# Negated scores, a bias for eight small exponentials, and another order of pieces in a two-stage transformer tower

## The chip, the cores and the metric

The program runs on one core of one Trainium2 chip. The metric is the device time of one execution in microseconds (us), the median of the runs. Five engines work from queues of their own: TensorE (PE, with its weight loads PEld), VectorE (DVE), ScalarE (ACT), GpSimd (POOL) and SyncE (SP), which issues the DMAs. Each works through its queue in order and waits on semaphores for the others.

## What is computed

The reference is a tower over 128 sequences of 128 tokens: a convolutional tokenizer with residual layer norms, an attention whose scores decay with distance, a mixture of experts, a windowed attention and a routed MLP. The change touches only the attention of the first part:

```python
scores = jnp.einsum('bhqd,bhkd->bhqk', q, k) / jnp.sqrt(jnp.float32(dk))
p_ = jax.nn.softmax(jnp.where(mask, scores, -1e+32), axis=-1) * mask
distcum = jnp.cumsum(p_, axis=-1)
disttotal = p_.sum(-1, keepdims=True)
dist = jax.lax.stop_gradient(jnp.sqrt(jnp.clip((disttotal - distcum) * pos, 0.0)))
total_effect = jnp.clip(jnp.exp(dist * gamma), 1e-05, 100000.0)
scores = jnp.where(mask, scores * total_effect, -1e+32)
p = jax.nn.softmax(scores, axis=-1)
```

There are two softmaxes a pair of sequences, each with the maximum of its row taken off before the exponential.

## The kernel before

`tower` runs two stages one after the other with a barrier between them: `token_attention_stage` (tokenizer and first attention) and `layer_stage` (the rest), which the change leaves alone. The first stage goes over 64 pairs of sequences. A pair passes through some 70 small pieces (a convolution, a layer norm, a transposition, ...), each on one engine, and each signals a semaphore with the piece's name in the table `s`.

The stage is pipelined by hand. Each engine has a `body(t, par, live)` with its pieces in a fixed order, and `each_pair` calls it for t = 0, 1, ...: the first iterations written out, then a loop of four iterations a turn (`eng.Fori`), then the last iterations, in which only old pairs are left. A piece under `live(d)` works in iteration t on pair t - d. So d is its offset, and the largest d the depth of the pipeline. `after(engine, s[name], n)` waits until a piece has been done n times, `freed` until a PSUM bank's last reader is done. An engine that waits holds up all pieces behind it in its list.

TensorE's order before, with offsets: low 5, V 6, conv3 first half 2, turned2 9, hid_turned 5, conv3 second half 2, out 11, K 5, Q 5, PV 9, res_turned 3, a_turned 10, conv2 first part 1, S 5, projected 3, conv2 second part 1, turned0 8, x_turned 4, conv1 first part 0, turned1 8, conv1 second part 0 (lines 715 to 858). `low` is a convolution over tokens, `S` the scores, `turned0` to `turned2` transpose the probabilities, `PV` multiplies them with V.

The pieces of the softmaxes: ScalarE copies the scores from PSUM to `Ss`, 128 x 1536 (line 684). The first 512 columns are the first query half (8 heads x 64 keys), the other 1024 the second (8 heads x 128 keys). VectorE takes the row maximum of each head (`max1`, line 540), GpSimd subtracts it from both parts into `E1` (`x1`, line 390), ScalarE takes one exponential over all 1536 columns (`e1`, line 612). VectorE sums from the right with a scan (line 470) and multiplies with the distances (`dist1`, line 491), GpSimd multiplies with the reciprocal of the sum (`d_ready`, line 374), ScalarE takes logarithm, square root and the decay (`ln_d`, `exp_d`, `eff`, lines 687, 707, 596), VectorE multiplies with the scores (`s2`, line 494) and takes the maximum again (`max2`, line 559), GpSimd subtracts (`x2`, line 395), and ScalarE takes the exponential into `Pp` (`p_ready`, line 646). Other pieces that are named below: `resn`/`normed3` (line 360), `cd1` and `cd2` (differences of neighbouring inputs, lines 385 and 369), `xh` (line 380) and `h_kept` (line 365) on GpSimd; `KT` (line 651), `PT0` (line 695), `rstd5` (line 609), `resT`, `xT`, `rc2` on ScalarE; `hid` (line 460), `normed1` (line 476), `scaled1` (line 465), `scaled2` (line 575), `normed2` (line 423) on VectorE.

Of the kernel before, what the change touches and what calls it, by code (L numbers as in the profile page):

```python
# [141 lines left out]
def token_attention_stage(st, c):  # L142
# [29 lines left out]
    s0 = sb("s0", [128, 3, 2, J])  # L172
    s1 = sb("s1", [128, 3, 2, J])
    s2 = sb("s2", [128, 2, 2, J])
# [165 lines left out]
    with nc.Block() as block:  # L340
        @block.sync
        def _(sp):

            def body(t, par, live):
                if live(0) and not (isinstance(t, int) and t >= PAIRS):
                    after(sp, s["scaled0"], t - 1)
                    sp.dma_start(xin[:, par % 2], a["x"][bass.ds(2 * t, 2)].rearrange("g t k -> t g k")).then_inc(x_loaded[par % 2], 16)
            each_pair(sp, 0, body, 4, 16)

        @block.gpsimd  # L350
        def _(pool):
# [3 lines left out]
            def body(t, par, live):  # L355
                if live(3):
# [6 lines left out]
                if live(4):  # L363
                    after(pool, s["h_tok"], t - 3)
                    pool.tensor_tensor(h_all[:, bass.ds(t - 4, 1)].rearrange("p u s d -> p (u s) d"), hcur[:, (par - 4) % 2], unit[:], ALU.mult).then_inc(s["h_kept"], 1)
                if live(1):
                    after(pool, s["normed1"], t)
                    after(pool, s["conv2"], t - 2)
                    pool.tensor_tensor(cd2[:, (par - 1) % 2], cin2[:, (par - 1) % 2, 0:3:2], cin2[:, (par - 1) % 2, 1].unsqueeze(1).to_broadcast([128, 2, 2, J + 4]), ALU.subtract).then_inc(s["cd2"], 1)
                if live(6):  # L370
                    after(pool, s["dist1"], t - 5)
                    after(pool, s["recip1"], t - 5)
                    for k, (e, n) in enumerate(zip(parts(Dd[:, (par - 6) % 2]), (HALF, T))):
                        i = pool.tensor_tensor(e, e, spread(rT[:, (par - 6) % 2, 8 * k:8 * k + 8], n), ALU.mult)  # L374
                    i.then_inc(s["d_ready"], 1)
                if live(4):
                    after(pool, s["x_turned"], t - 4)
                    counted(pool, xh_n, ready, s["var4"], s["rstd4"])
                    for k in range(2):
                        i = pool.tensor_scalar(xh[:, k, 0:D], hcur[:, (par - 4) % 2, k], amv[:, (par - 4) % 2, k, 0:1], arstd[:, (par - 4) % 2, k:k + 1], ALU.subtract, ALU.mult)  # L380
                    i.then_inc(s["xh"], 1)
                if live(0):
                    after(pool, s["normed0"], t + 1)
                    after(pool, s["conv1"], t - 1)
                    pool.tensor_tensor(cd1[:, par % 2], cin1[:, par % 2, 0:3:2], cin1[:, par % 2, 1].unsqueeze(1).to_broadcast([128, 2, 2, J + 4]), ALU.subtract).then_inc(s["cd1"], 1)
# [6 lines left out]
                if live(7):  # L392
                    after(pool, s["max2"], t - 6)
                    for k, (e, n) in enumerate(zip(parts(Dd[:, (par - 7) % 2]), (HALF, T))):
                        i = pool.tensor_tensor(e, e, spread(mx[:, (par - 7) % 2, 1, 8 * k:8 * k + 8], n), ALU.subtract)  # L395
                    i.then_inc(s["x2"], 1)
            each_pair(pool, 7, body, 4, 16)

        @block.vector
        def _(dve):  # L400
# [5 lines left out]
            def body(t, par, live):  # L406
# [11 lines left out]
                if live(2):  # L418
                    after(dve, s["scaled2"], t - 1)
                    after(dve, s["rstd2"], t - 1)  # L420
                    after(dve, s["conv3"], t - 3)
                    for g in range(2):
                        i = dve.scalar_tensor_tensor(out=cin3[:, (par - 2) % 2, :, g, 2:2 + J], in0=s2[:, :, g], scalar=rstd[:, 2, (par - 2) % 2, g:g + 1],  # L423
                                                     in1=ln1[:, 1], op0=ALU.mult, op1=ALU.add)
                    i.then_inc(s["normed2"], 1)
                if live(0):
                    after(dve, s["var0"], t + 1)
                    for g in range(2):
                        i = dve.scalar_tensor_tensor(out=s0[:, :, g], in0=xin[:, par % 2].rearrange("p g (j w) -> p w g j", w=3)[:, :, g], scalar=mv[:, 0, par % 2, g, 0:1],
                                                     in1=ln0[:, 0], op0=ALU.subtract, op1=ALU.mult)  # L430
# [1159 lines left out]
```

## Time and profile before

| | |
|---|---|
| median of 3 runs | 2996.69 us (2995.72 to 2998.16) |
| profiled execution, its own time | 3001.54 us |
| its span, first to last instruction | 2999.7 us |
| busy: PE, PEld, DVE, ACT, POOL | 2782.0 (93%), 2464.9 (82%), 2429.2 (81%), 1843.9 (61%), 1599.7 (53%) us |
| first stage, first matmul of conv1 to the end | 36.7 to 1882.8 us |
| mean granted clock of TensorE | 0.92 |

The profile shows one execution. Busy time leaves out waiting and the handling of semaphores. The granted clock of TensorE is given as a share of full speed: 1.00 is 2.4 GHz, 0.50 is 1.2 GHz, and a value between them is the mean of a stretch that has both.

### The profile page before, as it was taken

How to read it: one execution, taken by the hardware profiler on the slowest of the kernel's cores; microseconds unless marked ns; L12 is line 12 of the kernel's file. 1: busy time of each engine (PE TensorE's matmuls, PEld its weight loads, DVE VectorE, ACT ScalarE, POOL GpSimd, SP SyncE). 2: the span in 40 equal slices, each digit the busy share in tenths (PEclk: the TensorE clock that was granted, in tenths of full speed). 3: DMA queues.
4: the chain of work that ended last, by engine and by line, in shares of the span. 5: the costliest groups of instructions: out<-in, count | busy, mean ns of one | idle time of the engine just before them, and what ended most of it. 6: DMA issues, size and time to landing. Idle time of an engine off the chain costs nothing. (4 is left out here: it accounts for less than half of the span.)

```text
span 2999.7 us, 75874 instructions
## 1 busy us (share of the span) xinstructions
PE 2782.0 (93%) x25744; PEld 2464.9 (82%) x25808; DVE 2429.2 (81%) x7464; ACT 1843.9 (61%) x4357; POOL 1599.7 (53%) x2012
## 2 busy tenths in 40 slices
PE   4989999999999999999999987489999999999998
PEld 4878999988998998999899966378777777777786
DVE  3679999999999998998999974278877787777884
ACT  1356666666666666656666664267776777776773
POOL 1356665566656655655665573245545545545442
PEclk9999999999999999999999975589999999999997
DMA  2000000000000000000000000100000000000000
GB/s 88 12 9 9 7 10 10 9 7 10 9 9 7 9 9 10 7 9 9 9 7 9 1 1 1 38 4 14 15 12 13 14 11 14 14 11 14 11 14 18
DMA packets 51761, 37.14 MB, mean 12 GB/s; under 512 B 23574, under 2 KB 50456, under 8 KB 51352
## 3 DMA queue, kind: packets, MB, share of 16 engines
q1 hardware_dynamic: 51480, 33.40, 4.3%
q8 instruction: 176, 2.88, 0.4%
q14 instruction: 105, 0.86, 0.1%
HBM read 29.18 MB, written 4.19 MB: 11 GB/s over the span
## 5 line engine op out<-in xcount | busy, mean ns | idle before, releaser
L360 POOL TENSOR_SCALAR ta_resn<-ta_y,ta_mv_t,ta_rstd_t 128x128 f32<-128x128 f32 x128 | 151.0, 1188 | 564.2 <-ACT ta_rstd_t L637 564.2
L374 POOL TENSOR_TENSOR ta_Dd<-ta_Dd,ta_rT 128x512 f32<-128x512 f32 (+1 forms) x128 | 260.5, 2054 | 13.1 <-DVE ta_Dd L491 13.1
L390 POOL TENSOR_TENSOR ta_E<-ta_Ss,ta_mx 128x512 f32<-128x512 f32 (+1 forms) x128 | 185.5, 1471 | 127.0 <-DVE ta_mx L540 127.0
L470 DVE TENSOR_TENSOR_SCAN ta_R<-ta_cont,ta_E 128x1536 f32<-128x1536 f32 x64 | 216.4, 3382 | 6.0 <-ACT ta_E L612 6.0
L1031 POOL TENSOR_SCALAR ly_tok<-ly_hcur,ly_mv,ly_rstd 128x64 f32<-128x64 f32 x128 | 78.3, 622 | 244.3 <-ACT ly_rstd L1264 244.3
L844 PE MATMUL psum<-ta_cin,ta_w 128*128 128x256 f32 x640 | 193.8, 384 | 10.9 <-DVE ta_cin L515 10.9
L395 POOL TENSOR_TENSOR ta_Dd<-ta_Dd,ta_mx 128x512 f32<-128x512 f32 (+1 forms) x128 | 188.3, 1492 | 12.2 <-DVE ta_mx L559 12.2
L684 ACT ACTIVATE ta_Ss<-psum 128x1536 f32<-128x1536 f32 x64 | 92.9, 1451 | 151.4 <-PE psum L814 151.4
L737 PE MATMUL psum<-ta_cin,ta_w 128*128 128x128 f32 x1280 | 169.3, 289 | 2.5 <-DVE ta_cin L423 2.5
L737 PEld LDWEIGHTS psum<-ta_cin,ta_w 128*128 128x128 f32 x1280 | 157.4, 201 | 6.8 <-DVE ta_cin L423 2.7
L826 PE MATMUL psum<-ta_cd,ta_w 128*128 128x128 f32 x1280 | 158.4, 278 | 0.0
L575 DVE SCALAR_TENSOR_TENSOR ta_s<-ta_y,ta_mv_t,ta_ln 128x128 f32<-128x128 f32 x128 | 155.8, 1256 | 2.3
L1379 PE MATMUL psum<-ly_tokT,ly_w 128*128 128x256 f32 x512 | 147.7, 439 | 6.6 <-DVE ly_G L1107 5.9
L751 PE MATMUL psum<-ta_cin,ta_w 128*128 128x128 f32 x1280 | 153.4, 274 | 0.0
L826 PEld LDWEIGHTS psum<-ta_cd,ta_w 128*128 128x128 f32 x1280 | 149.9, 193 | 0.0
L751 PEld LDWEIGHTS psum<-ta_cin,ta_w 128*128 128x128 f32 x1280 | 147.9, 191 | 0.0
L1048 POOL TENSOR_SCALAR ly_x<-ly_hA,ly_mv,ly_rstd 128x64 f32<-128x64 f32 x128 | 74.6, 595 | 125.5 <-ACT ly_rstd L1314 125.5
L779 PE MATMUL psum<-ta_V,ta_PTH 128*128 128x18 f32 x1024 | 140.6, 282 | 0.0
L494 DVE SCALAR_TENSOR_TENSOR ta_Dd<-ta_Dd,ta_Ss 128x1536 f32<-128x1536 f32 x64 | 138.7, 2168 | 0.0
L1388 PE MATMUL psum<-ly_w,ly_G 128*128 128x64 f32 x1024 | 137.7, 278 | 0.0
L540 DVE TENSOR_REDUCE ta_mx<-ta_Ss 128x8 f32<-128x512 f32 (+1 forms) x128 | 115.8, 946 | 26.8 <-ACT ta_Ss L684 26.5
L845 PEld LDWEIGHTS psum<-ta_cin,ta_w 128*128 128x128 f32 x640 | 122.0, 191 | 18.7
(303 smaller groups left out, 9084.5 us busy)
## 6 DMA issues: line engine op xcount, KB each, us to landing
ta_xin<-in_x_dram SPq DMA_DIRECT2D x64, 192.0 KB, 2.6
ly_wsel<-in_r_wr_dram SPq DMA_DIRECT2D x64, 129.0 KB, 2.1
out_dram<-ly_fin SPq DMA_DIRECT2D x128, 32.0 KB, 2.0
ta_w<-in_w_dram SPq DMA_DIRECT2D x1, 1280.0 KB
ta_w<-in_w_dram SPq DMA_DIRECT2D x1, 960.0 KB
ta_posg<-in_c_pos_dram SPq DMA_DIRECT2D x1, 768.0 KB
ta_cont<-in_c_cont_dram SPq DMA_DIRECT2D x1, 768.0 KB
ta_w<-in_w_dram SPq DMA_DIRECT2D x1, 640.0 KB
```

Of the source, the lines that this page charges most:

```text
L360: i = pool.tensor_scalar(resn[:, (par - 3) % 2, g], y3[:, (par - 3) % 2, g].rearrange("p h j -> p (h j)"), mv[:, 3, (par - 3) % 2, g, 0:1] ...
L374: i = pool.tensor_tensor(e, e, spread(rT[:, (par - 6) % 2, 8 * k:8 * k + 8], n), ALU.mult)
L390: i = pool.tensor_tensor(e, x, spread(mx[:, (par - 5) % 2, 0, 8 * k:8 * k + 8], n), ALU.subtract)
L395: i = pool.tensor_tensor(e, e, spread(mx[:, (par - 7) % 2, 1, 8 * k:8 * k + 8], n), ALU.subtract)
L470: dve.tensor_tensor_scan(R[:, 0:SA][:, ::-1], cont[:, ::-1], E1[:, ::-1], 0.0, ALU.mult, ALU.add).then_inc(s["scanned"], 1)
L575: i = dve.scalar_tensor_tensor(out=s2[:, :, g], in0=y2[:, (par - 1) % 2][:, :, g], scalar=mv[:, 2, (par - 1) % 2, g, 0:1], in1=ln1[:, 0], ...
L737: i = pe.matmul(c3[:, 0], w3[:, kh * 2 + kw, 0:128], cin3[:, (par - 2) % 2, kw, :, kh:kh + J], start=n == 0, stop=n == len(taps2) - 1)
L751: i = pe.matmul(c3[:, 1], w3[:, kh * 2 + kw, 128:256], cin3[:, (par - 2) % 2, kw, :, kh:kh + J], start=n == 0, stop=n == len(taps2) - 1)
L779: i = pe.matmul(O[:, H0 + h].rearrange("p g e -> p (g e)"), PTH[:, h], V9[:, (par - 9) % 4, :, h], start=True, stop=True)
L826: i = pe.matmul(c2[:, w], w2[:, kh * 2 + w], cd2[:, (par - 1) % 2, w, :, kh:kh + J], start=False, stop=kh == 4, skip_group_check=True)
L844: pe.matmul(c1[:, 1:3], w1[:, kh * 3], cin1[:, par % 2, 0:2, :, kh:kh + J], start=kh == 0, stop=False, skip_group_check=True)
L1379: i = pe.matmul(psum[:, 2 + e // 2, 256 * (e % 2):256 * (e % 2) + 256], w1[:, e], tokT[:, (par - 3) % 2], start=True, stop=True)
```

## The change

The scores are stored negated (`scale=-1.0` in the copy), the two maxima become minima of the negated scores, and the exponentials have `scale=-1.0`. GpSimd now subtracts only in the first query half (512 columns). In the second, the row minimum of a head enters as the bias of an exponential of its own: eight of 128 columns, then one of 512 for the first half, for `e1` and for `p_ready`. `s0`, `s1`, `s2` have two buffers. The order of all five lists and the offsets are new; the depth is 10 iterations in place of 11, and 12 in place of 16 iterations are written out ahead of the loop.

TensorE's order after, with offsets: res_turned 4, x_turned 5, turned0 8, projected 4, low 5, conv1 first part 2, turned1 8, hid_turned 5, conv1 second part 2, K 5, V 5, Q 5, turned2 8, conv3 first half 3, S 5, conv3 second half 3, out 10, PV 8, conv2 first part 2, a_turned 9, conv2 second part 2.

ScalarE after: resT 4, xT 5, rc2 3, e1 6, rstd5 5, PT0 8, act2 3, hT 5, rstd2 3, rstd0 1, PT1 8, rc1 2, KT 5, V 5, QT 5, PT2 8, act1 2, p_ready 7, rstd1 2, rstd4 4, S 5, act3 3, ln_d 6, rstd3 3, exp_d 6, aT 9, eff 6.

VectorE after: var0 0, s2 7, h_tok 4, sum2 3, var5 5, max2 7, hid 5, var2 3, scaled0 1, scaled2 3, normed2 3, scan 6, sum1 2, recip1 and dist1 6, var4 4, var1 2, scaled1 2, h_written 10, normed1 2, normed0 1, var3 3, max1 5, att 8.

GpSimd after: cd1 2, x2 7, d_ready 6, cd2 2, xh 4, h_kept 4, normed3 3, x1 5.

```diff
-    s0 = sb("s0", [128, 3, 2, J])
...
+    s0 = sb("s0", [128, 2, 3, 2, J])
...
-                    for k, (x, e, n) in enumerate(zip(parts(Ss[:, (par - 5) % 2]), parts(E1[:]), (HALF, T))):
-                        i = pool.tensor_tensor(e, x, spread(mx[:, (par - 5) % 2, 0, 8 * k:8 * k + 8], n), ALU.subtract)
-                    i.then_inc(s["x1"], 1)
...
+                    pool.tensor_tensor(parts(E1)[0], parts(Ss[:, (par - 5) % 2])[0], spread(mx[:, (par - 5) % 2, 0, 0:8], HALF), ALU.subtract).then_inc(s["x1"], 1)
+            each_pair(pool, 7, body, 4, 12)
...
+                        i = dve.tensor_reduce(mx[:, (par - 7) % 2, 1, 8 * k:8 * k + 8], e, AX_X, ALU.min)
...
-                if live(6):
-                    after(act, s["x1"], t - 5)
-                    act.activation(E1[:], E1[:], ACT.Exp).then_inc(s["e1"], 1)
...
+                if live(6):
+                    after(act, s["max1"], t - 5)
+                    after(act, s["x1"], t - 5)
+                    after(act, s["scanned"], t - 6)
+                    for h in range(H0):
+                        act.activation(parts(E1)[1][:, h], parts(Ss[:, (par - 6) % 2])[1][:, h], ACT.Exp, bias=mx[:, (par - 6) % 2, 0, 8 + h:9 + h], scale=-1.0)
+                    act.activation(E1[:, 0:SL], E1[:, 0:SL], ACT.Exp, scale=-1.0).then_inc(s["e1"], 1)
...
+                if live(7):
+                    after(act, s["max2"], t - 6)
+                    after(act, s["x2"], t - 6)
+                    after(act, s["turned2"], t - 7)
+                    for h in range(H0):
+                        act.activation(parts(Pp)[1][:, h], parts(Dd[:, (par - 7) % 2])[1][:, h], ACT.Exp, bias=mx[:, (par - 7) % 2, 1, 8 + h:9 + h], scale=-1.0)
+                    act.activation(Pp[:, 0:SL], Dd[:, (par - 7) % 2, 0:SL], ACT.Exp, scale=-1.0).then_inc(s["p_ready"], 1)
...
-                    act.activation(Ss[:, (par - 5) % 2], S, ACT.Copy).then_inc(s["S"], 1)
+                    act.activation(Ss[:, (par - 5) % 2], S, ACT.Copy, scale=-1.0).then_inc(s["S"], 1)
...
-            each_pair(pe, 11, body, 4, 16)
+            each_pair(pe, 10, body, 4, 12)
```

## Rows read from the trace of the kernel before

**Rows 1.** Windows: stretch, span, busy PE PEld DVE ACT POOL, PEclk, DMA
```profile
36.67:286.10 249.43, 228.91 (x2050) 212.11 (x2058) 175.87 (x478) 112.57 (x295) 113.80 (x97) 0.92 0.04 11
286.10:1709.50 1423.40, 1391.33 (x13210) 1294.40 (x13261) 1310.64 (x2965) 892.10 (x2028) 871.46 (x676) 0.94 0.03 8
1709.50:1882.80 173.30, 138.75 (x1000) 117.94 (x1003) 107.08 (x198) 94.03 (x172) 87.24 (x60) 0.66 0.00 1
```

**Rows 2.** Windows: two iterations, each from one P.V to the next
```profile
874.72:900.08 25.36, 25.20 (x257) 23.62 (x256) 24.13 (x55) 17.11 (x40) 16.63 (x13) 1.00 0.03 9
900.08:927.48 27.40, 26.73 (x257) 25.05 (x256) 26.30 (x61) 17.14 (x40) 17.40 (x15) 0.94 0.03 8
```

**Rows 3.** Waits, 400 to 1600 us: total us, times, longest
```profile
PE psum L722 <- issue: 18.1, 10, 2.1
...
PE psum L785 <- POOL ta_resn L360: 3.4, 7, 0.6
```

**Rows 4.** Timeline of TensorE, 800 to 818 us: start, duration, line
```profile
801.71 0.60 PE L844 MATMUL psum<-ta_cin,ta_w 128*128 128x256 f32 x2
...
805.00 0.60 PE L849 MATMUL psum<-ident,ta_Pp 128*128 128x128 f32 x4
...
816.38 0.56 PE L757 MATMUL psum<-ta_wo,ta_aT 65*128 65x64 f32 x4
...
817.46 1.08 PE L777 MATMUL psum<-ta_VL,ta_PTL 128*128 128x36 f32 x8
```

**Rows 5.** Windows, right behind that P.V
```profile
821.00:822.00 1.00, 1.00 (x7) 1.00 (x6) 1.00 (x1) 0.94 (x6) 1.00 (x1) 0.50 0.06 16
```

**Rows 6.** Lines of GpSimd, 400 to 1600 us: busy us, mean ns, idle before
```profile
L374 POOL TENSOR_TENSOR ta_Dd<-ta_Dd,ta_rT 128x1024 f32<-128x1024 f32 x44 | 84.2, 1914 | 0.0
...
L360 POOL TENSOR_SCALAR ta_resn<-ta_y,ta_mv_t,ta_rstd_t 128x128 f32<-128x128 f32 x88 | 92.4, 1059 | 392.0 <-ACT ta_rstd_t L637 392.0
...
L369 POOL TENSOR_TENSOR ta_cd<-ta_cin 128x272 f32<-128x272 f32 x44 | 89.6, 2036 | 0.0
...
L390 POOL TENSOR_TENSOR ta_E<-ta_Ss,ta_mx 128x1024 f32<-128x1024 f32 x43 | 81.6, 1898 | 0.0
...
L380 POOL TENSOR_SCALAR ta_xh<-ta_hcur,ta_amv,ta_arstd 128x64 f32<-128x64 f32 x88 | 60.7, 700 | 0.0
...
L390 POOL TENSOR_TENSOR ta_E<-ta_Ss,ta_mx 128x512 f32<-128x512 f32 x44 | 45.9, 1044 | 77.6 <-DVE ta_mx L540 77.6
...
L385 POOL TENSOR_TENSOR ta_cd<-ta_cin 128x272 f32<-128x272 f32 x44 | 33.6, 764 | 0.0
```

**Rows 7.** Lines of ScalarE, 400 to 1600 us
```profile
L612 ACT ACTIVATE ta_E<-ta_E 128x1536 f32<-128x1536 f32 x44 | 64.6, 1468 | 0.0
...
L651 ACT ACTIVATE ta_KT<-psum,ta_hm 128x128 f32<-128x128 f32 x176 | 50.3, 368 | 1.1
...
L695 ACT ACTIVATE ta_PTL<-psum 128x512 f32<-128x512 f32 x44 | 26.3, 597 | 5.5
```

**Rows 8.** Timeline of ScalarE at KT: start, duration, line, count
```profile
817.91 1.14 ACT L651 ACTIVATE ta_KT<-psum,ta_hm 128x128 f32<-128x128 f32 x4
```

**Rows 9.** Lines of VectorE, 400 to 1600 us
```profile
L575 DVE SCALAR_TENSOR_TENSOR ta_s<-ta_y,ta_mv_t,ta_ln 128x128 f32<-128x128 f32 x86 | 112.1, 1342 | 1.5
...
L423 DVE SCALAR_TENSOR_TENSOR ta_cin<-ta_s,ta_rstd_t,ta_ln 128x128 f32<-128x128 f32 x88 | 25.6, 334 | 0.0
```

**Rows 10.** Timeline of TensorE in the drain
```profile
1781.74 1.39 PE L722 MATMUL psum<-ta_convw,ta_xT 65*64 65x64 f32 x40
...
1802.41 2.40 PE L722 MATMUL psum<-ta_convw,ta_xT 65*64 65x64 f32 x40
...
1844.99 1.90 PE L777 MATMUL psum<-ta_VL,ta_PTL 128*128 128x36 f32 x8 [0.16 <-ACT ta_PTH L622]
...
1857.92 1.89 PE L777 MATMUL psum<-ta_VL,ta_PTL 128*128 128x36 f32 x8
```

More of the change, by code:

```diff
@@ L362, in body @@
                     i.then_inc(s["normed3"], 1)
[L363 to L369, printed above, removed]
-                if live(6):
[L371 to L385, printed above, removed]
                 if live(5):
@@ new lines, in body @@
+                if live(2):
+                    after(dve, s["var1"], t - 1)
+                    after(dve, s["normed1"], t - 3)
+                    for g in range(2):
+                        i = dve.scalar_tensor_tensor(out=s1[:, (par - 2) % 2, :, g], in0=y1[:, (par - 2) % 2][:, :, g], scalar=mv[:, 1, (par - 2) % 2, g, 0:1],
+                                                     in1=ln0[:, 0], op0=ALU.subtract, op1=ALU.mult)
+                    i.then_inc(s["scaled1"], 1)
+                if live(10):
+                    after(dve, s["out_done"], t - 9)
+                    after(dve, s["h_kept"], t - 9)
+                    hv = h_all[:, bass.ds(t - 10, 1)].rearrange("p u s d -> p (u s) d")
+                    dve.tensor_tensor(hv, X[:, 0:128].rearrange("p (s d) -> p s d", s=2), hv, ALU.add).then_inc(s["h_written"], 1)
@@ new lines, in body @@
+                if live(2):
+                    after(dve, s["scaled1"], t - 1)
+                    after(dve, s["rstd1"], t - 1)
+                    after(dve, s["conv2"], t - 3)
+                    for g in range(2):
+                        i = dve.scalar_tensor_tensor(out=cin2[:, (par - 2) % 2, :, g, 2:2 + J], in0=s1[:, (par - 2) % 2, :, g], scalar=rstd[:, 1, (par - 2) % 2, g:g + 1],
+                                                     in1=ln0[:, 1], op0=ALU.mult, op1=ALU.add)
+                    i.then_inc(s["normed1"], 1)
@@ new lines, in body @@
+                if live(1):
+                    after(dve, s["scaled0"], t)
+                    after(dve, s["rstd0"], t)
+                    after(dve, s["conv1"], t - 2)
+                    for g in range(2):
+                        i = dve.scalar_tensor_tensor(out=cin1[:, (par - 1) % 2, :, g, 2:2 + J], in0=s0[:, (par - 1) % 2, :, g], scalar=rstd[:, 0, (par - 1) % 2, g:g + 1],
+                                                     in1=ln0[:, 1], op0=ALU.mult, op1=ALU.add)
+                    i.then_inc(s["normed0"], 1)
@@ L572, in body @@
[L572 to L578 removed]
+            each_pair(dve, 10, body, 4, 12)
@@ L793, in body @@
-                if live(1):
-                    after(pe, s["normed1"], t)
-                    after(pe, s["act2"], t - 1)
-                    for kh in range(5):
-                        i = pe.matmul(c2[:, 2], w2s[:, kh], cin2[:, (par - 1) % 2, 1, :, kh:kh + J], start=kh == 0, stop=kh == 4, skip_group_check=True)
+                if live(8):
+                    freed(pe, t, (s["PT1"], 8), (s["PT0"], 8), (s["att"], 9), (s["PT2"], 9))
+                    for n in range(4):
+                        i = pe.transpose(Y[:, 128 * n:128 * n + 128], Pp[:, 1024 + 128 * n:1152 + 128 * n], ident[:])
+                    i.then_inc(s["turned2"], 1)
@@ L798, in body @@
+                if live(3):
+                    after(pe, s["normed2"], t - 2)
+                    after(pe, s["act3"], t - 3)
+                    for n, (kh, kw) in enumerate(taps2):
+                        i = pe.matmul(c3[:, 0], w3[:, kh * 2 + kw, 0:128], cin3[:, (par - 3) % 2, kw, :, kh:kh + J], start=n == 0, stop=n == len(taps2) - 1)
                 if live(5):
@@ new lines, in body @@
+                if live(2):
+                    after(pe, s["normed1"], t - 1)
+                    after(pe, s["act2"], t - 2)
+                    for kh in range(5):
+                        i = pe.matmul(c2[:, 2], w2s[:, kh], cin2[:, (par - 2) % 2, 1, :, kh:kh + J], start=kh == 0, stop=kh == 4, skip_group_check=True)
+                if live(9):
+                    after(pe, s["att"], t - 8)
+                    freed(pe, t, (s["h_written"], 10), (s["hT"], 5), (s["hid"], 5), (s["xT"], 5), (s["aT"], 10))
+                    for k in range(2):
+                        i = pe.transpose(X[:, 128 * k:128 * k + 128], att[:, k], ident[:])
+                    i.then_inc(s["a_turned"], 1)
```

570 lines of the change are left out of this document (271 added, 299 removed).

## The prediction

> **What bounds the kernel now.** I read the page's busy times first (TensorE is the busiest, in both stages), then the stretches of the first stage, then single iterations, the waits, and last the lines that the change touches. The change lies wholly in the first stage, so I cut that stage at the first matmul of conv1 (line 844) of the first, the twelfth and the last pair: 249.4 us in which the pipeline fills, 1423.4 us in which it is full, 173.3 us in which it drains [rows 1]. The full stretch holds 52 intervals of 1423.4/52 = 27.37 us, and TensorE is busy in 1391 of 1423 us: it sets the pace there. VectorE is close behind (1311), ScalarE (892) and GpSimd (871) are at 61 to 63%. In the drain TensorE is busy 139 of 173 us and its clock is 0.66: chains between engines set the pace.
>
> Single iterations, cut at the first P.V matmul (line 777), are not alike [rows 2]: 25.36 us at granted clock 1.00, 27.40 at 0.94. So TensorE's work, end to end at its upper level of 2.4 GHz, is 25.36 us. The turn of the loop (four iterations a turn, line 858) costs 18.1 us in 44 iterations, 0.41 each; waits for GpSimd's `resn` 3.4/44 = 0.08 [rows 3]. What is left, 27.37 - 25.36 - 0.41 - 0.08 = 1.52 us, is time at the lower level, 1.2 GHz. Where it lies is seen in one iteration: out (0.5 us, from 816.38), K and Q (0.6 us, up to 817.46) and P.V (2.7 us, to about 820.2) are a run of 3.8 us of small matmuls [rows 4], and right behind it the granted clock is 0.50 [rows 5], where conv2's matmuls lie. I take that run as what the fall follows.
>
> **The change part by part.**
>
> *Subtractions leave GpSimd.* It loses the two 1024-wide ones of 1.9 us, 3.8 us a pair (one stands in [rows 6] for both). GpSimd was not the bound, so by itself this is worth nothing; what it can give is slack to what stands behind it in the queue.
>
> *Eight small exponentials on ScalarE, twice a pair.* Each 1536-wide one of 1.47 us becomes eight of 128 with a bias pointer and one of 512. Nearest row: four 128-wide copies with a pointer (`KT`) follow each other in 1.14 us though one alone takes 0.37, so one is worth (1.14 - 0.37)/3 = 0.26 in a queue; the 512-wide one counts 0.60 [rows 7, 8]. Then 8 x 0.26 + 0.5 (0.60, overlapped by 0.1) = 2.6 us, or 8 x 0.37 + 0.60 = 3.6 us if nothing overlaps; I take 2.6, since the row shows the overlap in this kernel. That is +1.2 (up to +2.1) twice a pair: ScalarE goes from 892/52 = 17.2 to 19.6 (21.4) of 27 us. It has the room, so the sum counts 0 directly; what it costs is delay in the queue, below. The Trainium skill ("ScalarE: Activation LUTs", section What ACT_TABLE_LOAD costs) speaks against many small ones: a fixed 186 ns, 0.833 ns an element, some 93 ns for a pointer operand, some 93 ns overlapped. An estimate by that page is 2.9 us a group, 0.3 above mine, and the sum would be the same while the queue has room.
>
> *Negated scores, minimum for maximum, two buffers for s0 to s2.* The same instructions with another constant or operator: 0. No DMA is added; the x load still waits only for `scaled0`.
>
> *The new order, in the loop.* TensorE's pieces are the same, so 25.36 stays. The turn of the loop stays: 0.41. Time at 1.2 GHz: K and Q leave the run, so out and P.V make 3.2 us of small matmuls instead of 3.8, followed by conv2 in full size. No row shows such a run. Bounds: 1.52 (unchanged) and 0.3 (nearly gone); I take 1.0, nearer to unchanged since P.V itself stays whole.
>
> New waits: I laid the pieces of the new order end to end with the durations of before. On TensorE, from the transposes of `resn`: low at 1.3, the first part of conv1 at 2.6 (3.3 us, 801.71 to 805.00 [rows 4]), the second transposes of P at 5.9, those of hid at 6.3, P.V at 18.8, conv2 at 21.5, end 25.36. On ScalarE the copies resT, xT and rc2 (some 0.3 each as queued, 0.37 alone), e1 (2.6), the two small ones of rstd5 (0.4) and PT0 (0.6) must be done by 5.9: started at 0.4 they end at about 5.0, or 6.0 with unoverlapped exponentials, a wait of 0 to 0.3. Behind e1, which now waits for `max1` and `x1`, rstd5, PT0, act2 and hT are queued, and TensorE waits for PT0 and, over VectorE's hid, for rstd5. On GpSimd, behind `normed1` (about 20.2), stand cd2, xh, h_kept, normed3 and x1. In the rows of before cd2 takes 2.04 us and the same subtraction for conv1 0.76, xh 2 x 0.70, normed3 2 x 1.06, x1 1.04 [rows 6]; with h_kept at 0.5, normed3 ends between 25.0 and 26.3, and the next iteration wants it at 25.36: a wait of 0 to 0.9; x1 ends at 0.7 to 2.0 of the next iteration, so e1 may start 1 us late, and PT0 then lies at 6.0. All of this is at full clock; in an iteration with its 1.6 us at 1.2 GHz, which falls behind P.V, GpSimd and VectorE get that much more room and the waits are gone. I take 0.2 us on the mean, bounds 0 and 1.2 (0.9 + 0.3).
>
> The slow GpSimd and VectorE rows belong together: a two-tensor operation of VectorE takes 0.33 us in one place (line 423) and 1.34 in another (line 575), beside GpSimd's subtractions [rows 9]. The Trainium skill ("SBUF — State Buffer", section SBUF: two separate sides) says that one port pair is shared by the two engines and that whoever starts first holds it for the whole instruction. By it the shorter GpSimd list frees VectorE at line 575, but d_ready (its wide instruction takes 1.91 us [rows 6]) now lies beside scaled1 and normed1, each of which could wait that long for it; in full that would bring the waits to their upper bound, and the sum by it is 52 x 1.0 = 52 us more.
>
> Interval: 25.36 + 0.41 + 1.0 + 0.2 = 26.97, say 27.0. Over 52: 52 x (27.0 - 27.37) = -19 us.
>
> *The drain.* Counted from the iteration that holds conv1, a pair's P.V came nine iterations later and its out eleven; now six and eight. The last conv1 of before was followed by 7.2 us of its own iteration, five iterations with low to S (107.3 us, 21.5 each; the last full ones 20.7, 1781.74 to 1802.41 [rows 10]), two of some 14, two of 12.9 (1844.99 to 1857.92 and the next [rows 10]), and 4.6 us: 173.3 in all. Now: the last conv1's iteration to its end, 24 us; three with low to S at 20.7 = 62; one without low but with scan and d_ready, 16; two of 12.9 = 26; the last transposes, 4. Sum 132, so -42 us. Bounds: -55 if the shorter GpSimd list also shortens these chains, -20 if the longer exponentials (2.4 us an iteration in four) and half a pipeline more work each lengthen them.
>
> *The fill.* Before, the first eleven intervals lacked 11 x 27.37 - 249.4 = 51.7 us of a full pipeline's time. With eight iterations to fill I take 8/11 of it, 37.6: 11 x 27.0 - 37.6 = 259.4, or +10; the waits for `resn` that TensorE has while the pipeline fills may go with GpSimd's shorter list, so I take +5, bounds -5 and +20.
>
> Sum: -19 - 42 + 5 = -56 us. The profiled execution took 3001.54 us by its own time (span 2999.7), so 2945.5; the median of the runs lies 4.85 below that execution, hence **2941 us**.
>
> **The rivals.**
>
> *A, the clock stays up.* If the shorter run of small matmuls hardly ever brings the clock down, 0.3 replaces 1.0: interval 26.3, 52 x -1.07 = -56, with -42 and +5: -93, **2904 us**. For it: iterations of 25.36 exist now. Against it: P.V stays in one piece, and at 25.36 the waits above bite.
>
> *B, ScalarE's queue takes TensorE's place (slower).* Place: `x1` at the end of GpSimd's list, e1 behind it, PT0 and rstd5 behind e1. If the exponentials don't overlap (3.6 instead of 2.6) and x1 comes 2 us into the iteration, PT0 ends at 6.6 (2.0 + 3.6 + 0.4 + 0.6) instead of 5.9 and hid's transposes, K, Q and S all move; p_ready, lengthened likewise, puts S, ln_d, exp_d and eff late, and VectorE's s2 at the head of the next iteration waits for eff. 1.9 us of new waits an iteration give 28.9: 52 x 1.5 = +80, drain -34, fill +5: +51, **3048 us**. It decides from an interval of 28.1, where 52 x 0.7 = 37 eats drain and fill. For it: three chains without slack. Against it: ScalarE has 27 - 19.6 us of room.
>
> *C, hidden anyway.* The loop keeps 27.4, the drain's chain (s2, max2, hid, scan, dist1, d_ready, ln_d, exp_d, eff) only grows denser: drain -15, fill +12: within a few us of **2994**.
>
> **How the numbers follow.** Forecast 0.52, A 0.20, B 0.18, C 0.10. The forecast's own range is 2915 to 2970. The range takes in A and C and leaves out most of B: from 26.2 a loop with a drain of -50 (2890) to an interval of 28.0 with a drain of -25 (3010). About 0.2% (6 us) is what a measurement of this kernel can tell from no change. Faster 0.75: forecast, A and a third of C; same 0.07; slower 0.18, which is B.
>
> **What would show it.** Right: granted clock over the full stretch above 0.94 and below 1.00; intervals of conv1 between 26.5 and 27.5; drain near 132 us after the last conv1; KT-like spacing of the exponentials (0.26). Wrong: TensorE waiting in every iteration for PT0, xT, resT or `resn` (B), a clock near 1.00 (A), a drain above 150 (C).

## The result, and the profile after

| | before | after |
|---|---|---|
| median of 4 runs | 2996.81 us | 2979.00 us (2976.95 to 2979.62) |
| profiled execution, its own time | 3001.54 us | 2979.62 us |

The ratio is 0.9939, 95% interval 0.9922 to 0.9956. The change gains 18 us; 56 were forecast. One of the four runs of the kernel with P.V split, below, took 3725.64 us at a granted clock of 0.67; its row in the table takes all four, and the other three alone give a median of 2961.87 us and a ratio of 0.9875. Lines below are those of the changed kernel, where conv1's first matmul is line 759.

The stretches, cut as in [rows 1]: stretch, span, busy PE PEld DVE ACT POOL, granted clock, DMA.

```profile
37.53:297.25 259.72, 247.95 (x2275) 229.28 (x2283) 195.24 (x519) 151.19 (x441) 83.46 (x98) 0.95 0.04 11
297.25:1720.71 1423.46, 1374.63 (x13213) 1274.71 (x13261) 1220.37 (x2954) 1026.98 (x2861) 507.21 (x572) 0.96 0.03 9
1720.71:1859.90 139.19, 111.78 (x778) 93.68 (x778) 81.92 (x161) 88.40 (x216) 36.33 (x34) 0.64 0.00 1
```

The drain lost 34 us (173.3 to 139.2), the fill grew by 10 (249.4 to 259.7). The full stretch takes 1423.46 us, and took 1423.40: 52 intervals of 27.37 us, before and after. GpSimd is busy 364 us less in it, VectorE 90 less, and the clock is higher, 0.96 for 0.94. None of that shortens the stretch: what the change gains lies in the drain.

Three iterations in a row, as in [rows 2]:

```profile
860.64:887.18 26.54, 25.44 (x256) 23.51 (x257) 23.70 (x57) 19.79 (x56) 9.74 (x11) 1.00 0.04 10
887.18:914.33 27.15, 26.99 (x257) 25.19 (x257) 23.15 (x57) 19.72 (x56) 9.77 (x11) 0.94 0.03 9
914.33:943.35 29.02, 27.32 (x257) 25.19 (x257) 23.23 (x57) 19.83 (x56) 9.75 (x11) 0.94 0.03 9
```

The iteration at clock 1.00 takes 26.54 us where it took 25.36, with TensorE idle for 1.1 us of it. The one at 0.94 takes 27.15 and has hardly any idle time. The third has a turn of the loop. So there are two kinds of ordinary iteration: one waits, the other is slow.

What TensorE waits for in the full stretch, as in [rows 3]: total us, times, longest.

```profile
PE psum L759 <- DVE ta_hcur L421: 17.3, 29, 1.5
PE psum L726 <- issue: 16.3, 12, 1.8
...
PE psum L738 <- DVE ta_att L576: 6.7, 20, 0.4
```

Two new waits, both for VectorE: conv1's first part for `h_tok`, which reads the PSUM bank that conv1 is to write (PSUM, `psum` in the rows, is where TensorE's products lie), and `turned0` for `att`, which reads the bank that `turned0` is to write. VectorE's timeline in the first of the three iterations (start, duration, line, in brackets the idle time before it; `...` marks rows left out):

```profile
860.95 0.29 DVE L528 TENSOR_TENSOR h_all<-psum,h_all 128x128 f32 x1 [2.05 <-PE psum L833]
861.16 0.74 DVE L534 SCALAR_TENSOR_TENSOR ta_cin<-ta_s,ta_rstd_t,ta_ln 128x192 f32<-128x192 f32 x2
...
866.00 1.10 DVE L572 TENSOR_TENSOR ta_rs<-ta_rs,ta_rowm 128x16 f32<-128x16 f32 x1
867.13 0.59 DVE L576 TENSOR_TENSOR ta_att<-psum,ta_rs 64x128 f32<-64x128 f32 x2
...
868.63 1.72 DVE L416 SCALAR_TENSOR_TENSOR ta_Dd<-ta_Dd,ta_Ss 128x1536 f32<-128x1536 f32 x1
870.39 0.29 DVE L421 TENSOR_TENSOR ta_hcur<-psum,ta_bias_out 128x128 f32<-128x128 f32 x1
```

`h_written` (line 528) waits 2.05 us for the product `out` (line 833), and behind it in VectorE's list stand, without a gap, `normed1`, `normed0`, `var3`, `max1`, `att`, `var0`, `s2` and `h_tok`. TensorE at the end of that chain:

```profile
867.87 0.63 PE L738 MATMUL psum<-ident,ta_Pp 128*128 128x128 f32 x4 [0.32 <-DVE ta_att L576]
...
870.82 0.67 PE L759 MATMUL psum<-ta_cin,ta_w 128*128 128x256 f32 x2 [0.62 <-DVE ta_hcur L421]
```

From `out` over VectorE to conv1 and on to the next `out` runs a ring through two engines, and its length is the interval of these iterations. In the other kind of iteration, P.V and what is behind it:

```profile
887.18 1.03 PE L842 MATMUL psum<-ta_VL,ta_PTL 128*128 128x36 f32 x8
888.05 1.94 PE L844 MATMUL psum<-ta_V,ta_PTH 128*128 128x18 f32 x16
889.83 2.38 PE L850 MATMUL psum<-ta_cin,ta_w2s 128*128 128x128 f32 x10
```

The granted clock there is:

```profile
889.00:890.00 1.00, 1.00 (x10) 0.98 0.00 0
890.00:891.00 1.00, 1.00 (x6) 0.50 0.00 0
```

As in [rows 5], TensorE falls to 1.2 GHz right behind `out` and P.V.

### The profile page after: what moved, and what is told of

The parts are those of the page before. It is cut to its first block and busy times, and to the rows that moved or that the text cites. A ratio compares the mean times of both kernels' runs of the same rounds, so it can differ in the third digit from the quotient of the medians.

```text
span 2977.6 us, 76795 instructions
## 1 busy us (share of the span) xinstructions
PE 2763.5 (93%) x25744; PEld 2443.6 (82%) x25808; DVE 2329.8 (78%) x7464; ACT 2011.9 (68%) x5381; POOL 1148.6 (39%) x1884
## 5 line engine op out<-in xcount | busy, mean ns | idle before, releaser
L367 POOL TENSOR_TENSOR ta_Dd<-ta_Dd,ta_rT 128x512 f32<-128x512 f32 (+1 forms) x128 | 185.4, 1470 | 477.7 <-DVE ta_Dd L495 477.7
L362 POOL TENSOR_TENSOR ta_Dd<-ta_Dd,ta_mx 128x512 f32<-128x512 f32 x64 | 69.7, 1090 | 413.8 <-DVE ta_mx L441 413.8
L861 PEld LDWEIGHTS psum<-ta_cd,ta_w 128*128 128x128 f32 x1280 | 172.8, 217 | 0.0
L674 ACT ACTIVATE ta_Pp<-ta_Dd,ta_mx 128x128 f32<-128x128 f32 x512 | 156.2, 400 | 1.6 <-POOL ta_Dd L362 1.6
L372 POOL TENSOR_TENSOR ta_cd<-ta_cin 128x272 f32<-128x272 f32 x64 | 55.7, 870 | 263.0 <-DVE ta_cin L534 263.0
L605 ACT ACTIVATE ta_E<-ta_Ss,ta_mx 128x128 f32<-128x128 f32 x512 | 156.3, 396 | 0.0
L1378 PE MATMUL psum<-ly_mw,ly_OR 128*128 128x64 f32 x1024 | 136.1, 292 | 4.6 <-DVE ly_OR L1095 4.6
L1378 PEld LDWEIGHTS psum<-ly_mw,ly_OR 128*128 128x128 f32 x1024 | 133.5, 211 | 6.6 <-DVE ly_OR L1095 5.7
L1249 ACT ACTIVATE ly_qkv<-psum 128x768 f32<-128x768 f32 x64 | 51.9, 811 | 120.9 <-PE psum L1358 120.9
L1393 PEld LDWEIGHTS psum<-ly_w,ly_G 128*128 128x128 f32 x1024 | 129.0, 198 | 0.0
```

Of the source, the lines that this page charges most:

```text
L605: act.activation(parts(E1)[1][:, h], parts(Ss[:, (par - 6) % 2])[1][:, h], ACT.Exp, bias=mx[:, (par - 6) % 2, 0, 8 + h:9 + h], scale=-1.0)
L674: act.activation(parts(Pp)[1][:, h], parts(Dd[:, (par - 7) % 2])[1][:, h], ACT.Exp, bias=mx[:, (par - 7) % 2, 1, 8 + h:9 + h], scale=-1.0)
L861: i = pe.matmul(c2[:, w], w2[:, kh * 2 + w], cd2[:, (par - 2) % 2, w, :, kh:kh + J], start=False, stop=kh == 4, skip_group_check=True)
L1378: i = pe.matmul(M1[:, 64 * k:64 * k + 64], OR[:, n // 2, n % 2, k].rearrange("p g t -> p (g t)"), mw[:, n // 2, n % 2], start=n == 0, stop ...
L1393: i = pe.matmul(M0[:, 64 * k:64 * k + 64], G[:, (par - 4) % 2, e, n], w2[:, e], start=False, stop=e == NP - 1)
```

## The experiments

Each ratio is to runs of the kernel before beside it, so the ratios compare across the table (the kernel before took 2996.8 to 3002.1 us beside them). Interval and clock are those of the full stretch in the profiled execution (mean of 52); "shortest" is that of its common iterations without a fall of the clock.

| kernel | median us | ratio | 95% interval | interval us | shortest us | clock |
|---|---|---|---|---|---|---|
| before | | 1 | | 27.37 | 25.36 | 0.94 |
| changed kernel | 2979.0 | 0.9939 | 0.9922 to 0.9956 | 27.37 | 26.54 | 0.96 |
| order alone | 2991.1 | 0.9960 | 0.9944 to 0.9976 | 27.56 | 26.73 | 0.97 |
| arithmetic alone | 3023.6 | 1.0072 | 1.0057 to 1.0086 | 27.89 | 26.45 | 0.93 |
| `h_tok` ahead of `s2` | 2977.9 | 0.9923 | 0.9910 to 0.9935 | 27.50 | 26.17 | 0.96 |
| `h_written` later | 2958.7 | 0.9859 | 0.9844 to 0.9874 | 27.07 | 25.77 | 0.96 |
| P.V split | 2963.7 | 0.9881 | 0.9863 to 0.9899 | 27.22 | 26.55 | 1.00 |
| P.V split, `h_written` later | 2918.4 | 0.9731 | 0.9718 to 0.9745 | 26.46 | 25.75 | 0.99 |
| `out` earlier | 2942.9 | 0.9797 | 0.9775 to 0.9819 | 26.97 | 25.45 | 0.96 |
| `out` earlier, P.V split | 2904.8 | 0.9676 | 0.9661 to 0.9692 | 26.39 | 25.43 | 0.98 |
| the same, old arithmetic | 2954.7 | 0.9838 | 0.9823 to 0.9853 | 26.90 | 26.17 | 0.99 |
| the same, new arithmetic, fewer turns | 2872.7 | 0.9581 | 0.9567 to 0.9596 | 25.65 | 25.43 | 0.99 |
| kernel before, P.V split | 2958.7 | 0.9850 | 0.9835 to 0.9864 | 26.78 | 25.98 | 0.98 |
| exponentials twice | 3018.6 | 1.0046 | 1.0031 to 1.0061 | 28.09 | 26.64 | 0.96 |

**VectorE's list.** One step of it was moved, in two kernels (`...` in the cuts of code marks what is left out):

```diff
@@ h_tok_first
+                    dve.tensor_tensor(hcur[:, (par - 4) % 2], pO[:, 0:128]...).then_inc(s["h_tok"], 1)
                 if live(7):
                     after(dve, s["eff"], t - 6)
...
-                    dve.tensor_tensor(hcur[:, (par - 4) % 2], pO[:, 0:128]...).then_inc(s["h_tok"], 1)
@@ out_sum_later
-                    dve.tensor_tensor(hv, X[:, 0:128]..., hv, ALU.add).then_inc(s["h_written"], 1)
                 if live(2):
                     after(dve, s["scaled1"], t - 1)
...
                     i.then_inc(s["normed0"], 1)
+                    dve.tensor_tensor(hv, X[:, 0:128]..., hv, ALU.add).then_inc(s["h_written"], 1)
```

> The changed kernel with one step of VectorE's list moved: h_tok stands ahead of s2 instead of behind it. Theory 1 (VectorE's list sets the pace of the iterations without a fall of the clock: conv1's first part waits for h_tok, which shares its PSUM bank, and h_tok stands behind att, var0 and s2): conv1's wait for h_tok, 15.4 us in 44 iterations, goes; the wait of turned0 for att stays. 15.4 x 52/44 = 18 us less at most, I expect 10 to 18 less than the changed kernel's 2979, so 2961 to 2969; iterations without a fall go from 26.55 to about 26.0 us. Theory 2 (the clock gives it back: with less idle time on TensorE the clock falls more often): the wait goes, the mean interval stays at 27.3, time within 4 us of 2979. Theory 3 (ScalarE's list with the longer exponentials is what TensorE waits for in the end): the wait moves to another copy of ScalarE, within 4 us of 2979.

> The changed kernel with one step of VectorE's list moved: h_written, which waits 2.05 us for the product out, stands behind normed1 and normed0 instead of ahead of them. Theory 1: everything behind it on VectorE up to att, s2 and h_tok comes up to 1.9 us earlier, so both waits of TensorE go (15.4 + 6.1 us in 44 iterations, x 52/44 = 25 us): 2950 to 2962, iterations without a fall near 25.4 to 25.7 us. Theory 2 (the clock gives it back): both waits go but the granted clock of the full stretch falls below 0.95, within 6 us of 2979. Theory 3 (ScalarE): within 4 us of 2979, new waits for its copies.

With `h_tok` first its wait is gone, the shortest iterations lose 0.37 us, and the mean interval is not shorter (27.50). That is what theory 2 asked for, and the time is that of the changed kernel: 22 of 52 iterations are now of 27.4 us, with the fall. With `h_written` later (the full stretch, then TensorE's waits):

```profile
294.77:1702.58 1407.81, 1389.87 (x13264) 1283.68 (x13260) 1206.59 (x2954) 1021.13 (x2861) 507.87 (x572) 0.96 0.03 9
```

```profile
PE psum L726 <- issue: 12.4, 12, 1.6
PE psum L759 <- DVE ta_hcur L421: 5.3, 20, 0.9
```

17.3 + 6.7 us of waiting became 5.3 and the shortest iterations 25.77, so theory 1 holds for the waits. But only 0.30 of the 0.77 us that the shortest lost reach the mean: 25 iterations are now of 27.1 us where 17 were. Both theories are right at once: the ring set one kind of iteration, the clock the other.

**The two parts of the change, each alone.** The order with the old exponentials, and the kernel before with the new ones:

```diff
@@ order_alone, x1 and e1 (x2 and p_ready alike)
-                    pool.tensor_tensor(parts(E1)[0], parts(Ss[:, (par - 5) % 2])[0], ..., ALU.subtract)
+                    for k, (x, e, n) in enumerate(zip(parts(Ss[:, (par - 5) % 2]), parts(E1[:]), (HALF, T))):
+                        i = pool.tensor_tensor(e, x, ..., ALU.subtract)
...
-                    for h in range(H0):
-                        act.activation(parts(E1)[1][:, h], ..., ACT.Exp, bias=mx[...], scale=-1.0)
-                    act.activation(E1[:, 0:SL], E1[:, 0:SL], ACT.Exp, scale=-1.0)
+                    act.activation(E1[:], E1[:], ACT.Exp, scale=-1.0)
@@ arithmetic_alone, in the kernel before (max2 and p_ready alike; x1 and x2 as in the change)
-                        i = dve.tensor_reduce(mx[...], ap, AX_X, ALU.max)
+                        i = dve.tensor_reduce(mx[...], ap, AX_X, ALU.min)
...
-                    act.activation(E1[:], E1[:], ACT.Exp)
+                    for h in range(H0):
+                        act.activation(parts(E1)[1][:, h], ..., ACT.Exp, bias=mx[...], scale=-1.0)
+                    act.activation(E1[:, 0:SL], E1[:, 0:SL], ACT.Exp, scale=-1.0)
...
-                    act.activation(Ss[:, (par - 5) % 2], S, ACT.Copy)
+                    act.activation(Ss[:, (par - 5) % 2], S, ACT.Copy, scale=-1.0)
```

> The changed kernel with the old exponentials: GpSimd subtracts the minimum from all 1536 columns twice a pair, ScalarE takes one 1536-wide exponential each time; order, depth and buffers stay as changed. GpSimd has 3.8 us more an iteration, ScalarE some 2.8 us less. Theory 1 (VectorE's list): the loop's interval of 27.4 us stays or grows by what VectorE loses beside GpSimd's two more wide subtractions (they lay beside operations that took 1.3 instead of 0.33 us before the change), 0 to 1 us an iteration: 2979 to 3030. Theory 3 (ScalarE's list): shorter by up to 20 us. That the arithmetic brought most of the gain of the change would show as 2990 or more; that the order and depth alone brought it, as 2975 to 2983.

> The kernel before, in its own order and depth, with the new arithmetic alone: scores stored negated, minimum for maximum, GpSimd subtracts from 512 columns, eight exponentials of 128 columns with a bias and one of 512. Before, TensorE set the pace of the full stretch with 1391 of 1423 us busy. Theory: nothing to gain there but the 0.08 us an iteration that TensorE waits for resn; with some shortening of the drain 2985 to 2999. If ScalarE's longer list holds TensorE up in the old order (the rival B of the prediction): above 3010. If the arithmetic is what brought the gain of the change: 2975 to 2985.

The arithmetic alone also holds `max1`, `max2` and `e1` until the tiles that they share with the new exponentials are free.

By the ratios the order alone brings some two thirds of the gain (0.9960 of 0.9939); the two intervals overlap, so the share is rough. Its 2991 us lies where the arithmetic was expected to have brought most of the gain, but that bound was an absolute time, and the kernel before took 3000.5 us beside it. Where the gain lies is clearer. From the first matmul of the last conv1 to the end of the last `h_written` the kernel before takes 171.9 us, the order alone 138.9, the changed kernel 137.8 and the arithmetic alone 177.6: the shorter drain comes of the order and depth. In the full stretch the order alone is 10 us longer than the kernel before (1433.1 us).

The arithmetic alone makes the old order slower by 0.72%, above the 3010 us that were expected if ScalarE's longer list holds TensorE up (rival B). The full stretch grows by 26.8 us, and 15.8 of them are a new wait of TensorE:

```profile
PE psum L841 <- POOL ta_xh L380: 15.8, 19, 0.8
```

By its trace VectorE's reciprocals wait for the longer `p_ready`, GpSimd's `d_ready` stands behind them, and `xh` behind that; this chain was read, not tested apart. With the new order VectorE is what the arithmetic relieves: it is busy 1319 us in the full stretch with the wide subtractions, 1220 without, and TensorE's wait for `h_tok` is 32.5 and 17.3 us.

**The clock.** conv2's first part was put between the two parts of P.V, so that `out` and P.V are no longer one run of small matmuls; in one more kernel `out` was put ahead of S instead, and in another both were done:

```diff
@@ pv_split
                         pe.matmul(O[:, h:h + 2]..., PTL[:, h // 2], ...)
+                        i = pe.matmul(c2[:, 2], w2s[:, kh], ...)
+                if live(8):
                     for h in range(H0):
                         i = pe.matmul(O[:, H0 + h]..., PTH[:, h], ...)
                     i.then_inc(s["pv_done"], 1)
-                        i = pe.matmul(c2[:, 2], w2s[:, kh], ...)
@@ out_earlier
                         i = pe.matmul(c3[:, 0], w3[:, kh * 2 + kw, 0:128], ...)
+                        i = pe.matmul(X[:, 64 * k:64 * k + 64], aT[:, k], wo[:], start=True, stop=True)
...
                     i.then_inc(s["s_done"], 1)
...
                     i.then_inc(s["conv3"], 1)
-                        i = pe.matmul(X[:, 64 * k:64 * k + 64], aT[:, k], wo[:], start=True, stop=True)
```

> The changed kernel with conv2's first part (c2[:, 2], 5 taps, 1.36 us) put between the two parts of P.V (4 small matmul pairs, then 8), so that out and P.V are no longer one run of 3.2 us of small matmuls but 1.4 and 1.8 us. Theory 4 (that run is what the fall of TensorE's clock follows, and it is the fall that gives back what shorter waits gain): the granted clock of the full stretch rises from 0.96 to 0.99 or more, no iterations of 27.1 us are left, all take 26.55 plus up to 0.3 us, in which conv2 waits for normed1, which now is wanted 1.9 us earlier: mean 26.9 to 27.2 with the turn of the loop, 2955 to 2970. Theory 5 (the fall follows from how busy TensorE has been over the whole iteration, wherever the small matmuls lie): the 27.1 us iterations stay, 2979 to 2990.

> P.V split as in the run with that edit alone, and h_written behind normed0 as in the earlier run. Theory 4: neither the waits for h_tok and att nor the falls of the clock are left; all iterations take 25.8 us and the turn of the loop 0.4: mean 26.2, 52 x (26.2 - 27.4) = -62: 2912 to 2930. Theory 5: as with h_written moved alone, 2955 to 2965.

> The changed kernel with the product out moved ahead of S on TensorE (out is ready by then; aT lies 15 us earlier). It does two things: VectorE no longer waits 2.05 us for out at h_written, and the run of small matmuls ahead of conv2 is 2.7 instead of 3.2 us. Theory 1 (VectorE's list) asks for at least what moving h_written gave: 2950 to 2962 if the clock falls as often as there. Theory 4: if 2.7 us of small matmuls bring fewer falls, mean interval 26.2 to 26.8: 2915 to 2945.

> Both: out ahead of S, and conv2's first part between the two parts of P.V. Theory 4: no falls of the clock, no waits for h_tok and att: mean interval 26.0 to 26.2, 2905 to 2925. Theory 5: as with out moved alone.

P.V split alone, the full stretch and TensorE's waits:

```profile
291.78:1707.34 1415.56, 1345.63 (x13260) 1231.03 (x13260) 1233.20 (x2955) 1025.96 (x2859) 507.71 (x572) 1.00 0.03 9
```

```profile
PE psum L759 <- DVE ta_hcur L421: 34.6, 50, 1.5
PE psum L726 <- issue: 21.3, 12, 2.2
PE psum L847 <- DVE ta_cin L534: 14.6, 52, 0.3
```

The falls are gone from the ordinary iterations (clock 1.00) with the same matmuls, as theory 4 had it; three are left, behind turns of the loop. The gain is small again, since now nearly every iteration waits for VectorE (34.6 us for `h_tok` in 50 of 52). The changed kernel, `h_written` later, P.V split and both make a square: from 27.37 us, less waiting alone gives -0.30, no fall alone -0.15, both -0.91 (by the ratios -0.8, -0.6 and -2.1%). Each hid the other. `out` earlier alone is within its range, but not by fewer falls: 24 iterations still take 27.1 us. Two of its iterations in a row:

```profile
395.03:422.12 27.09, 27.09 (x259) 25.18 (x255) 23.72 (x58) 19.69 (x56) 9.75 (x11) 0.94 0.03 9
422.12:447.58 25.46, 25.46 (x259) 23.55 (x256) 23.13 (x57) 19.69 (x56) 9.75 (x11) 1.00 0.03 9
```

TensorE idles in neither, so the fall in the first came without idle time; why the second has none, with the same run in it, is not shown. With P.V split too, TensorE is left with its own 25.43 us in 33 iterations, again without idle time and now at clock 1.00. So it was not the waits for VectorE that kept the clock up with P.V split alone, which leaves the run of small matmuls as what the falls in ordinary iterations follow. TensorE's waits in this kernel:

```profile
PE psum L726 <- issue: 21.2, 12, 2.1
PE psum L759 <- DVE ta_hcur L421: 3.3, 5, 0.9
```

**The same split in the kernel before.**

```diff
@@ before_pv_split, as above
                         pe.matmul(O[:, h:h + 2]..., PTL[:, h // 2], ...)
+                        i = pe.matmul(c2[:, 2], w2s[:, kh], ...)
...
                     i.then_inc(s["pv_done"], 1)
...
                     i.then_inc(s["a_turned"], 1)
-                        i = pe.matmul(c2[:, 2], w2s[:, kh], ...)
```

> The kernel before, with one edit: conv2's first part put between the two parts of P.V. normed1 is ready when P.V begins there, and S comes no earlier than it did, so no wait should be added. Theory 4 (the run of out, K, Q and P.V is what the fall of the clock follows in this order too, 1.5 us an iteration): granted clock of the full stretch 0.98 or more, mean interval from 27.37 to 25.9 to 26.3, 52 x -1.1 to -1.5: 2920 to 2945. If transposes of resn and att, which now follow P.V's second part directly, keep the run long enough: 2980 to 3000.

The clock rose from 0.94 to 0.98, and this one move gains more (1.5%) than the whole change. The interval fell by 0.59 us where 1.1 to 1.5 were expected, since a wait was added after all (`x_turned` for `xh`, 0.3 us in 42 iterations; the shortest iteration is 25.98 us for 25.36), and since iterations with a turn of the loop still took 28.7 to 30.6 us.

**The arithmetic once more, and ScalarE's slack.** The old exponentials in the best order so far, and eight more exponentials ahead of `e1` in the changed kernel:

```diff
@@ scalar, exps_twice
+                    for h in range(H0):
+                        act.activation(extra[:, h], ..., ACT.Exp, bias=mx[...], scale=-1.0)
                     for h in range(H0):
                         act.activation(parts(E1)[1][:, h], ..., ACT.Exp, bias=mx[...], scale=-1.0)
```

> The kernel with out ahead of S and P.V split (2905), but with the old exponentials: GpSimd subtracts from 1536 columns, ScalarE takes one 1536-wide exponential each time. Theory 1: with the waits and the falls gone TensorE's own work is the bound (iterations of 25.4 us), and VectorE's list, which with these subtractions beside it is 1.9 us an iteration longer, comes back as the bound: 26.0 to 26.7 us an iteration, 2930 to 2970. If the arithmetic is worth nothing once the order is right: 2900 to 2912.

> The changed kernel with eight more exponentials of 128 columns ahead of each e1, into a tile that nobody reads: 2.4 us more on ScalarE an iteration, in front of rstd5, PT0, act2 and hT. It prices the slack of ScalarE's list. Theory 1 (VectorE's list and the clock, not ScalarE, set the loop): e1 ends at 871.0 where the second transposes of P start at about 874.1, with 0.4 for rstd5 and 0.6 for PT0 between, so some 2 of the 2.4 us are slack: 0 to 0.5 us an iteration, 2975 to 3005. Theory 3 (ScalarE's list is on the path already): the full 2.4 us an iteration, above 3080.

In the best order the new arithmetic is worth 1.6% (0.9838 to 0.9676), as theory 1 had it, and 0.2% in the changed kernel (0.9960 to 0.9939, with intervals that overlap). Without it TensorE waits 33.9 us for `h_tok`, in 48 of 52 intervals, and the shortest iteration is 26.17 us: VectorE's ring is at least 0.7 us longer than TensorE's own 25.43, and that shows only where nothing else covers it. With the exponentials twice TensorE waits for:

```profile
PE psum L762 <- DVE ta_hcur L422: 22.8, 30, 1.9
...
PE psum L767 <- ACT ta_PTL L618: 18.8, 23, 1.0
```

2.4 us more on ScalarE cost 0.71 an interval, more than the 0.5 expected, and the time lies 14 us above the range. So ScalarE's list had some 1.7 us of slack (an estimate, 2.4 - 0.71), and the first new wait behind it is for `PT0`, as rival B had it.

**The turn of the loop.** In the kernel with `out` earlier and P.V split:

```diff
-            each_pair(pe, 10, body, 4, 12)
+            each_pair(pe, 10, body, 16, 16)     # all five engines
```

> The kernel with out ahead of S and P.V split (2905), with sixteen iterations a turn of the loop instead of four (and sixteen instead of twelve written out ahead of it). There, 33 of 52 iterations take 25.4 us; what the mean of 26.39 has above that, 0.96 x 52 = 50 us, lies in the iterations with a turn and the ones behind them, 12 turns, 4.1 us each: TensorE idle for up to 2.2 us and a fall of the clock behind it in many. With 2 turns left in the stretch: 10 x 4.1 = 41 us less, 2860 to 2875. If the cost of a turn grows with the length of the loop's body, or a long body costs without a turn: 2895 to 2910.

```profile
290.53:1624.20 1333.67, 1329.14 (x13262) 1227.76 (x13261) 1208.40 (x2955) 1025.31 (x2861) 508.16 (x572) 0.99 0.03 9
```

48 of 52 intervals are now within 0.3 us of 25.43. This is the fastest kernel of the study, 0.9581 of the time before.

## Why the forecast was off

- **The loop, -19 forecast, 0 measured.** This is the step that failed: interval 25.36 + 0.41 + 1.0 + 0.2 = 27.0. TensorE's work is as assumed (25.43 in the kernels without waits). Idle time at the turn is 16.3/52 = 0.31 for 0.41. The time at 1.2 GHz costs 27.37 x 0.04 = 1.1 for 1.0, and its cause, the run of small matmuls, is shown by the split. **The new waits, 0.2, were mis-sized**: 24.0/52 = 0.46 by the rows of `h_tok` and `att`, and 26.54 - 25.43 = 1.1 us in an iteration without a fall (0.8 of it in the rows of these two), close to the upper bound of 1.2.
- **And they were the wrong waits.** The working followed ScalarE (`PT0`, `rstd5`) and GpSimd (`normed3`). In the full stretch TensorE waits for none of them. It waits for VectorE, whose list was not laid end to end though it was busy 1311 of 1423 us, through two PSUM banks that pieces share (`freed` at conv1 names `h_tok`, and at `turned0` `att`). The cause stood in the change: `h_written`, whose product comes late, now stands ahead of eight pieces of the list.
- **The terms were added as if they were independent.** The text saw that in an iteration with a fall the waits are gone, and took a small mean from that. The reverse decides: where fewer falls come, the waits show. So the interval is nearer to the larger of two than to a sum, as the square of four kernels shows.
- **The drain, -42 forecast, -34 measured; the fill, +5 and +10.** Both lie within their bounds. The drain's own sum, 132 of 173.3, gives -41; of the 7 us that it missed, most lie in the three iterations with `low` to S, which take 67.6 us (`turned0` from 1745.5 to 1813.0) for 62. The fill came out at 259.7 us, as its sum had it (259.4); the 5 us taken off for `resn` were not gained. With 0 in place of -19 they make -24; the profiled executions differ by 21.9.
- **The rivals.** The loop is that of C (27.4 us), which was given 0.10, with a drain that C had too small (-15). A's mechanism, fewer falls, is real but gains little while VectorE's ring stands (0.15 us an interval). B does not hold in the new order, by 1.7 us of slack; the old order with the new arithmetic is slower by 0.72%, by the reading above through a longer ScalarE list, which would be B's kind of loss in another place.
- **The signs.** Clock and interval lie where "right" had them (0.96; 27.37), but the range for the interval, 26.5 to 27.5, took in the 27.37 of before, so it could not tell a gain in the loop from none.
- **The exponentials.** Eight take 2.44 us, 0.3 apart, and a group with the one of 512 columns 2.96, where 2.6 was taken from the spacing of `KT`:

```profile
855.00 2.44 ACT L674 ACTIVATE ta_Pp<-ta_Dd,ta_mx 128x128 f32<-128x128 f32 x8
857.34 0.62 ACT L675 ACTIVATE ta_Pp<-ta_Dd 128x512 f32<-128x512 f32 x1
```

The estimate by the Trainium skill ("ScalarE: Activation LUTs", What ACT_TABLE_LOAD costs), 2.9 us, agrees with this better than the row that was used.

- **The shared port.** VectorE's `scaled2`, at 1.34 us in [rows 9], now takes 0.34, and `scaled1` 1.05 where it took 0.41 (VectorE's lines, 400 to 1600 us: busy us, mean ns, idle before; then `scaled1` in the kernel before):

```profile
L521 DVE SCALAR_TENSOR_TENSOR ta_s<-ta_y,ta_mv_t,ta_ln 128x192 f32<-128x192 f32 x87 | 88.3, 1053 | 1.6
...
L471 DVE SCALAR_TENSOR_TENSOR ta_s<-ta_y,ta_mv_t,ta_ln 128x128 f32<-128x128 f32 x88 | 26.6, 344 | 0.0
```

```profile
L465 DVE SCALAR_TENSOR_TENSOR ta_s<-ta_y,ta_mv_t,ta_ln 128x192 f32<-128x192 f32 x88 | 32.5, 410 | 0.0
```

In one iteration, `d_ready` on GpSimd and `scaled1` on VectorE (start, duration):

```profile
855.46 2.90 POOL L367 TENSOR_TENSOR ta_Dd<-ta_Dd,ta_rT 128x512 f32<-128x512 f32 x2 [7.53 <-DVE ta_Dd L495]
...
856.89 2.01 DVE L521 SCALAR_TENSOR_TENSOR ta_s<-ta_y,ta_mv_t,ta_ln 128x192 f32<-128x192 f32 x2
```

`d_ready` ends at 858.36. The first of the two `scaled1` ends just behind it, at 858.58, and the second takes 0.40 us. The rows agree with the Trainium skill ("SBUF — State Buffer", SBUF: two separate sides), by which the two engines share a port pair and whoever starts first holds it for the whole instruction. `normed1`, which the prediction named as well, keeps its 0.41 us (line 534). The cost moved to another line, and it is covered there: behind `scaled1` VectorE waits 2.05 us for `out` in any case. The waits of TensorE that came have another cause, the place of `h_written`.

## What to carry to other kernels

When a change reorders the lists of several engines, lay out the list of every one that is nearly as busy as the bound, not only of those that the change lengthens. Where iterations come in two kinds, one that waits and one at a lower clock, remove both causes before judging either: each alone moves the time little, because the other is already there. Follow every `freed` of a shared PSUM bank back through the list of the engine that empties it; a piece that waits for a late product belongs behind the pieces that don't. And look at where small matmuls stand in a row: putting a full-size piece between them cost 0.3 us of waiting an iteration in the kernel before and gained 1.5%.

## What the chip showed that was not expected

A turn of the loop costs more than its idle time. In the kernel with `out` earlier and P.V split, TensorE idles 1.76 us at one turn and goes on with transposes and small products; 1.1 us later the granted clock is 0.50, and stays there until 901.8, for 6.8 us. That iteration and the next, cut at conv1, and one without a fall:

```profile
869.40:898.28 28.88, 27.12 (x257) 24.83 (x255) 23.43 (x58) 20.91 (x59) 9.76 (x11) 0.94 0.04 10
898.28:925.45 27.17, 27.17 (x257) 24.89 (x256) 23.23 (x57) 18.67 (x52) 9.77 (x11) 0.94 0.03 9
925.45:950.89 25.44, 25.44 (x258) 23.51 (x256) 23.26 (x58) 19.71 (x56) 9.76 (x11) 1.00 0.03 9
```

Over 25.44 the first has 3.4 us and the second 1.7. The prediction priced a turn at its idle time; taking ten of twelve turns out of the stretch brought 32 us by the medians, 3.2 a turn. The profiled executions have 52 x 0.74 = 38 us, but the one with four iterations a turn was the longest of its five (2918.1 us).
